# First layer norm of an adaLN block: inverse roots in two halves, three tiles normalised on ScalarE, two tiles transposed before the first modulation column

**Trace summary.** How to read it: one execution, slowest core, us unless ns; L and a number is a source line. 1 busy time by engine, 2 the same in 40 slices (tenths; PEclk the granted TensorE clock), 3 DMA queues, 4 the chain that set the end, 5 groups by cost and what they waited for, 6 DMA issues and landing times.

```text
span 310.1 us, 4238 instructions; the slowest of 8 cores (309.0 to 310.1 us)
## 1 busy us (share of the span) xinstructions
PE 301.6 (97%) x1446; PEld 253.9 (82%) x1446; DVE 224.4 (72%) x396; ACT 185.7 (60%) x355; POOL 128.9 (42%) x113
## 2 busy tenths in 40 slices
PE   7799999999999999999999999999999999999993
PEld 7788888888888888888878888888887999888882
DVE  2788888878788877969888867759777857333335
ACT  5268468767758686665586695855881446353210
POOL 1143945889564555637275546544510210000002
PEclk9999999999999999999999999999999999999999
DMA  7992993266552961565143451300410009500003
GB/s 175 325 310 74 214 255 110 66 207 159 183 179 71 302 197 64 177 200 200 60 179 88 152 151 53 136 0 0 151 54 0 3 4 301 205 0 3 0 2 137
DMA packets 12727, 39.90 MB, mean 129 GB/s; under 512 B 1824, under 2 KB 2080, under 8 KB 12192
## 3 DMA queue, kind: packets, MB, share of 16 engines
q1 hardware_dynamic: 12272, 39.21, 41.2%
q10 hardware_dynamic: 432, 0.40, 0.4%
HBM read 38.55 MB, written 1.05 MB: 128 GB/s over the span
## 4 chain that ended last, share of the span: by engine, by line
PE 93%; DMA 3%; issue 1%; DVE 1%; SPq 1%; POOL 0%; POOLq 0%
PE bank L1021 87%; DMA w_int<-wmod_cols 3%; PE bank L1037 2%; PE bank L1152 1%; PE bank L1099 1%; PE bank L1161 1%; PE bank L1249 1%; SPq L307 1%; POOL res L445 0%; PE bank L1127 0%; PE bank L1102 0%; PE bank L1148 0%; PE bank L1132 0%; POOLq L79 0%; DVE hF L1001 0%
## 5 line engine op out<-in xcount | busy, mean ns | idle before, releaser
L1021 PE MATMUL bank<-hT_hl,w_hl 128*128 128x512 f32 (+1 forms) x676 | 153.0, 382 | 0.1
L1021 PEld LDWEIGHTS bank<-hT_hl,w_hl 128*128 128x128 f32 x676 | 123.5, 188 | 24.8 <-issue 0.5
L379 POOL TENSOR_TENSOR w_hl<-wqkv_raw,w_hl 128x512 fp32r<-128x512 f32 x48 | 61.7, 1300 | 32.2 <-ACT w_hl L470 28.7
L1021 PE MATMUL bank<-wo_hl,v_hl 128*128 128x512 f32 x208 | 50.0, 390 | 0.0
L501 ACT ACTIVATE bank<-bank,neg_max 128x512 f32<-128x512 f32 x62 | 40.8, 658 | 11.0 <-DVE neg_max L714 11.0
L1021 PE MATMUL bank<-k_hl,q_hl 128*128 128x512 f32 x192 | 46.1, 389 | 0.0
L1021 PEld LDWEIGHTS bank<-wo_hl,v_hl 128*128 128x128 f32 x208 | 38.9, 188 | 8.0
L714 DVE TENSOR_REDUCE neg_max<-bank 128x1 f32<-128x512 f32 x64 | 41.9, 687 | 0.8 <-PE bank L1021 0.6
L1021 PEld LDWEIGHTS bank<-k_hl,q_hl 128*128 128x128 f32 x192 | 36.0, 188 | 7.5
L400 POOL TENSOR_TENSOR wo_hl<-wo_raw,wo_hl 128x512 fp32r<-128x512 f32 x16 | 20.6, 1296 | 30.5 <-ACT wo_hl L484 30.5
L405 POOL TENSOR_TENSOR v_hl<-v_sum,v_hl 128x512 fp32r<-128x512 f32 x15 | 19.4, 1296 | 24.9 <-ACT v_hl L531 24.7
(11 more groups left out here) (140 smaller groups left out, 385.2 us busy)
## 6 DMA issues: line engine op xcount, KB each, us to landing
w_int<-wffn SPq DMA_DIRECT2D x15, 768.0 KB, 5.8
wqkv_raw<-wqkv SPq DMA_DIRECT2D x15, 512.0 KB, 5.4
wqkv_raw<-wqkv SPq DMA_DIRECT2D x18, 256.0 KB, 4.3
wo_raw<-wo SPq DMA_DIRECT2D x16, 256.0 KB, 3.8
wqkv_raw<-wffn SPq DMA_DIRECT2D x3, 768.0 KB, 5.5
w_int<-wmod_cols SPq DMA_DIRECT2D x4, 512.0 KB, 9.4
hF<-wmod_rows SPq DMA_DIRECT2D x4, 512.0 KB, 9.4
res<-x SPq DMA_DIRECT2D x4, 256.0 KB, 4.2
```

The costliest lines, as they stand in the source:

```text
L379: return pool.tensor_tensor(w_hl[:, h % 2, LO, cols], wqkv_raw[:, h % 2, a, :, :].rearrange("p k n -> p (k n)"), as_f32(w_hl[:, h % 2, HI, ...
L1021: ins = pe.matmul(out_, lhsT_hl(left), rhs_hl(right), start=start and n == 0, stop=stop and n == len(passes) - 1)
```

**Starting point.**

| what | value |
|---|---|
| time, median of 3 runs | 312.05 us (311.86 to 312.19) |
| the profiled execution: time | 311.86 us |
| the profiled execution: span of the slowest core (core 3) | 310.1 us |
| spans of the eight cores | 309.5, 309.4, 309.3, 310.1, 309.8, 309.1, 309.0, 309.4 us |
| granted TensorE clock, mean of each core | 0.995 to 1.000 |
| PE busy | 301.6 us, 97% of the span |
| DVE, ACT, POOL busy | 224.4, 185.7, 128.9 us |
| chain of waits, shares of the span | PE 93%, DMA 3%, issue 1%, DVE 1%, SPq 1% |

**Task.**

```python
def layernorm(x, eps=1e-05):
    m = mean(x, axis=-1); v = var(x, axis=-1)
    return (x - m) / sqrt(v + eps)

# x: (8, 512, 512), c: (8, 512), wmod: (512, 6*512)
mod = (silu(c) @ wmod).reshape(8, 6, 1, 512)
sa, ca, ga, sb, cb, gb = (mod[:, i] for i in range(6))
ga = sign(ga) * maximum(abs(ga), 0.25)       # the same for gb; sign(0) is 1
h = layernorm(x) * (1 + ca) + sa             # the stage that the change touches
x = x + ga * attention(h)                    # 16 heads of 128, w_qkv (512, 6144), w_o (2048, 512)
h = layernorm(x) * (1 + cb) + sb
return x + gb * ffn(h)                       # quantised weights, hidden width 1408
```

**Modification.** Statistics and inverse roots of the first layer norm are computed for tiles 0 and 1, then for tiles 2 and 3. ScalarE normalises tiles 0, 1 and 3, each with a shift column of its own; VectorE normalises tile 2 alone. TensorE transposes tiles 0 and 1 before the two column products of chunk 0, and tiles 2 and 3 after them. The warm-up has 44 transposes instead of 48.

```diff
-WARM_UP = 48
+WARM_UP = 44
+ACT_TILES = (0, 1, 3)
...
-        xn_shift = sb("xn_shift", [P, 1], f32)
+        xn_shift = sb("xn_shift", [P, ST], f32)
...
-            act.wait_ge(s_shift, 1)
-            act.activation(xn[:, ST - 1, :], res[:, ST - 1, :], ACT.Identity, scale=rstd[:, ST - 1:ST],
-                           bias=xn_shift[:, :]).then_inc(s_xn_act, 1)
+            for n, t in enumerate(ACT_TILES):
+                act.wait_ge(s_shift, n + 1)
+                act.activation(xn[:, t, :], res[:, t, :], ACT.Identity, scale=rstd[:, t:t + 1],
+                               bias=xn_shift[:, t:t + 1]).then_inc(s_xn_act, 1)
...
-            for t in range(ST):
-                dve.wait_ge(d_x[t], 16)
-                ln_stats(t)
-            ln_rstd(range(ST))
-            normalise(0)
-
-            dve.scalar_tensor_tensor(xn_shift[:, :], mv[:, ST - 1, 0:1], -1.0, rstd[:, ST - 1:ST], ALU.mult, ALU.mult).then_inc(s_shift, 1)
-            for t in range(1, ST - 1):
-                normalise(t)
+            for tiles in ((0, 1), (2, 3)):
+                for t in tiles:
+                    dve.wait_ge(d_x[t], 16)
+                    ln_stats(t)
+                ln_rstd(tiles)
+                for t in tiles:
+                    if t in ACT_TILES:
+                        dve.scalar_tensor_tensor(xn_shift[:, t:t + 1], mv[:, t, 0:1], -1.0, rstd[:, t:t + 1],
+                                                 ALU.mult, ALU.mult).then_inc(s_shift, 1)
+            normalise(2)
             mod1_cols(0)
             col_part(1)
...
-                pe.wait_ge(s_xn, ST + t)
+                pe.wait_ge(s_xn, t + 2)
...
-            modulation_col(0, SHIFT)
-            modulation_col(0, SCALE1)
             for t in range(ST):
-                if t < ST - 1:
-                    pe.wait_ge(s_xn, t + 1)
+                if t == 2:
+                    modulation_col(0, SHIFT)
+                    modulation_col(0, SCALE1)
+                if t in ACT_TILES:
+                    pe.wait_ge(s_xn_act, ACT_TILES.index(t) + 1)
                 else:
-                    pe.wait_ge(s_xn_act, 1)
+                    pe.wait_ge(s_xn, 1)
                 for k in range(KT):
                     ins = pe.transpose(ps[k][:, t * P:(t + 1) * P], xn[:, t, k * P:(k + 1) * P], ident[:, :])
```

**Outcome.** Run time stayed within half a per cent, down by 0.38%.

| | before | after |
|---|---|---|
| median of 11 runs | 311.94 us (lowest 311.61) | 311.25 us (310.81 to 311.51) |
| ratio after to before | | 0.9962, 95% interval 0.9948 to 0.9977 |
| the profiled execution: time | 311.86 us | 311.17 us |
| its longest span | 310.1 us (core 3) | 309.4 us (core 7) |
| mean span of its eight cores | 309.45 us | 308.79 us |

The kernel became faster: by 0.69 us in the medians, and by 0.38% (0.23 to 0.52%), or about 1.2 us, in the recorded ratio. These two differ, and a third figure lies between them: without one run of 333.33 us before, the listed times average 312.05 and 311.24 us, which is 0.81 us or 0.26%. The forecast was 311.4 us, 0.65 us less than 312.05.

A forecast was written before the change was run, and what follows sets the result against it. The prediction took TensorE, 97% busy, to bound the kernel, with slack only in the head. Of 0.95 us of transposes moved into idle time, 0.65 us came off 312.05, or 311.4 us, between 311.0 and 312.0 in 8 of 10 cases.

The forecast's parts named there:

- What bounds it: Whole kernel: TensorE bounds it, 97% busy; only the head, up to the first projection at 18.03 us, has slack.
- Idle time that takes eight transposes: Before chunk 0's columns on core 3: 1.56 us of TensorE idle time takes eight of sixteen transposes, 0.95 us.
- What is lost on the way: Chunk 1's modulation, waiting for VectorE, moves only from 15.64 to about 15.0; later chunks follow by 0.6 to 0.8 us.
- The sum: Whole kernel: the shorter head takes 0.65 us off 312.05, giving 311.4 us; chance of faster 0.50.
- The way to the other side: Late second tile on core 0: second chain 1.2 us later, 312.3 us if such a core is slowest; slower 0.08.

**Why the prediction was right in its mechanism and too small in its sum.**

**The main cause.** Eight of the sixteen transposes of the first layer norm moved from behind chunk 0's modulation columns into the time in which TensorE waits for them. From the start of these columns to the first projection a core then needs 6.74 us instead of 7.27 as a mean of eight (6.67 when the change ran again), and the median fell by 0.69 and 0.61 us in two timings. With the rest of the change kept and only TensorE's order put back, the stretch was 7.19 to 7.27 us again on seven of eight cores, and the kernel took 313.07 us against 312.02 before and 311.41 with the change (its runs under 312.7 us averaged 311.98, those before 311.93, those with the change 311.39). Eight transposes added at that place to the kernel before made it 0.79 us longer.

**What bounds it: right.** The prediction said that TensorE bounds the kernel and that a shorter head carries to the end. As a mean of eight cores the first projection moved from 17.16 to 16.59 us, and the span from 309.45 to 308.79.

**Idle time that takes eight transposes: right, but read from one core.** Tiles 0 and 1 were said to be normalised by about 9 us; on the slowest core ScalarE was done with both at 8.74, and the transposes took from 9.04 to 10.08. The columns did not begin later for it (9.89 us before, 9.84 after, means of eight cores). The 1.56 us of idle time that the prediction went by was the slowest core's alone: before, TensorE idled 0.46 to 0.83 us on four of the others and on three not at all, as the warm-up lasted until the columns. There the four warm-up transposes that the change leaves out help to make the room. ScalarE needed 1.52 us for two tiles. The Trainium skill, "ScalarE: Activation LUTs", section "What ACT_TABLE_LOAD costs", gives 186 ns + 0.833 ns a column for one ACTIVATE, 93 ns more for each pointer operand and an overlap of 93 ns; an estimate from that is 1.5 us for two, and the trace agrees with it.

**What is lost on the way: right in kind.** The prediction let 0.95 us of transposes shrink to 0.64 at chunk 1's column, because VectorE can't start its products before chunk 0's column is there. On the slowest core after, that column came 4.40 us after the columns of chunk 0 began, where it took 4.87 on the slowest core before: 0.47 us gained, not 0.64. The eight transposes left behind the columns took 1.04 us there, more than half of the 1.91 that sixteen took, and the sum on TensorE waited for VectorE's product. One core of eight saved nothing in the stretch, as its last block of `wmod` columns landed 0.57 us late for TensorE; this the prediction did not have.

**The sum: too small, and this is the step that failed.** It was "0.65 us off 312.05", the gain of the head alone. That is what the median shows (0.69), but the recorded ratio says 0.38% or about 1.2 us (310.9 us if applied to 312.05, just below the range given), and when repeated 0.27% or about 0.8 us. The prediction counted TensorE's idle time ahead of the columns as free and so put at nothing what long runs cost: in the kernel before, some cores lose granted clock in some runs, most likely after that wait, and the time is that of the unluckiest of eight cores. Of 33 runs of the kernel before, 10 lay over 312.7 us, and 7 of 264 cores had a mean granted clock of 0.992 or less; with the change it was 1 run of 22, its slowest core at 0.993, and no core of 176. One such core was caught in a trace, in the kernel with the columns put first: 1.89 us idle, then a granted clock of 0.50, 1.2 GHz, for some 3 us, and sixteen transposes in 3.38 us instead of 1.91. The Trainium skill, "TensorE: Matmul & The Clock Gate", section "What's actually happening", says that "the default state is throttled, and activity releases the throttle"; this trace agrees in so far as the clock came back to 1.00 while TensorE worked. That the wait is the place is supported by one more run: on a second chip, with four transposes more of warm-up in the kernel before, such cores went from 17 of 168 to none of 96.

Two figures bound what this second cause is worth. In the repetition the mean of the runs fell by 0.83 us (312.37 to 311.53), and that of the runs under 312.7 us by 0.54 (311.93 to 311.39); in the first timing by 0.81 (312.05 to 311.24) and 0.67 (311.91 to 311.24). So the head gave 0.54 to 0.67 us, near the 0.65 of the sum, and an estimate for the long runs is 0.1 to 0.3 us more. That still does not make the 1.2 us of the first recorded ratio; the rest of it stays open.

The limit of 0.992 counts too few. A stretch of some 3 us at half clock lowers the mean of a core by about 0.005 (an estimate, 0.5 x 3 / 310), and cores that lost none stand at 0.995 to 1.000, depending on what they were granted behind TensorE's last work. One that lost it should stand at 0.990 to 0.995, and the slowest core of each of the ten long runs does: five at 0.990 or 0.991, five at 0.994 or 0.995. Of cores with a span of 311.0 us or more and a mean clock of 0.995 or less there were 12 in 264 before and 1 in 176 with the change, and on the second chip 27 in 168 and, with the longer warm-up, 4 in 96. No trace of a long run of the kernel before shows where its clock was lost.

**The way to the other side: not seen.** A second tile of `x` as late as 5.64 us on core 0, which would have delayed the second half by 1.2 us, came in none of the sixteen cores profiled with the change; the statistics of both first tiles were done by 5.90 us on each, against 6.33 on that core. It was luck of the loads as far as these cores show, since nothing in the change keeps the second tile from being late. That the second half can bind is shown: with VectorE normalising tiles 0 and 1 first, TensorE waited up to 0.91 us for tile 2, and the kernel took 312.03 us, as before. ScalarE's share is therefore a condition of the gain, though not its source: with it, but TensorE's old order, there was none.

**What to carry to other kernels.**

Idle time of TensorE ahead of a wait is worth filling with work that must be done anyway: here it shortened what stands behind the wait by 0.53 us, and fewer cores lost the clock. Where the time is that of the slowest of eight cores, read the granted clock of every core and how runs scatter, not only the page of one core: a loss that strikes 12 cores in 264 strikes about one run in three (1 - (252/264)^8 = 0.31; 10 in 33 were long), and a forecast from one trace misses it. And before counting on an interleaved order, check that what feeds it comes in time: here two tiles had to go to ScalarE for it.

**What the runs showed of the hardware.**

With the columns put first, the granted clock of one core fell to 0.50 though TensorE had been busy from 1.73 to 8.30 us and then idle for only 1.89 us. It fell not in the idle time but after work had begun again: still 1.00 from 10 to 11 us, 0.91 from 11 to 12, 0.50 until 15. Idle times of up to 1.63 us there cost nothing on the other profiled cores.

The mean granted clock of a core also counts the time behind TensorE's last work. On core 1 of the kernel before, whose mean is 0.995, no clock was lost in the head, and TensorE's last work ended at 304.4 us:

```profile
core 1: us, PE busy (x) PEld busy (x) DVE busy (x) ACT busy (x) POOL busy (x), PEclk, DMA share, GB/s
303.00:306.00 3.00, 1.37 (x7) 0.79 (x5) 2.56 (x6) 0.00 (x0) 0.72 (x1) 1.00 0.69 257
306.00:309.00 3.00, 0.00 (x0) 0.00 (x0) 0.00 (x0) 0.00 (x0) 0.00 (x0) 0.56 0.30 98
```

On core 0, at a mean of 0.999, the same stretch reads 1.00. So a mean of 0.995 can be harmless or cost over a microsecond, and the span of the core has to be read beside it.

On every core profiled the first warm-up transposes ran at about 180 ns each (11 in 2 us) and later ones at about half of that (21 in 2 us), while the granted clock reads 1.00 throughout; when the rate doubled differed from core to core and run to run. The 44 transposes took from 6.3 us to 8.0 us for it. Half the rate is what half the clock would give; the record of the clock does not show it, so at the start the rate has to be looked at too.

The same kernel differed more between the two chips used than the change is worth: the kernel before took 312.02 us on one and 313.51 us on the other, and 7 of 264 cores lost the clock on the first, 17 of 168 on the second.
